# Zero products ahead of the first rows, and row shifts over all 128 rows, in a two-layer CIN kernel

**Profiler page.** The page is one execution under the profiler, slowest core; times in us unless marked ns, Lnnn a source line. Parts: engine busy times, 40 slices in busy tenths (PEclk is TensorE's granted clock), DMA queues, the critical chain, the costliest instruction groups (busy, mean ns, idle before and its releaser), DMA issues.

```text
span 1652.0 us, 19906 instructions
## 1 busy us (share of the span) xinstructions
PE 1639.0 (99%) x7204; PEld 868.8 (53%) x7204; DVE 1565.0 (95%) x464; ACT 1173.0 (71%) x1318; POOL 1555.8 (94%) x706
## 2 busy tenths in 40 slices
PE   8999999999999999999999999999999999999998
PEld 3445545555455455455555554554555545545542
DVE  5799999999999999999999999999999999999977
ACT  2577776777777777767777777777677777777752
POOL 3699999999999999999999999999999999999984
PEclk9999999999999999999999999999999999999999
DMA  8786567676567665676665676656767667766433
GB/s 208 188 191 155 137 154 178 148 164 149 141 166 172 162 152 140 154 178 148 163 150 141 169 172 160 154 138 153 177 149 163 150 144 166 172 160 154 114 77 79
DMA packets 78083, 255.67 MB, mean 155 GB/s; under 512 B 14496, under 2 KB 15648, under 8 KB 77856
## 3 DMA queue, kind: packets, MB, share of 16 engines
q1 hardware_dynamic: 77840, 254.34, 64.8%
q10 hardware_dynamic: 144, 0.07, 0.0%
HBM read 136.38 MB, written 0.52 MB: 83 GB/s over the span
## 4 chain that ended last, share of the span: by engine, by line
PE 97%; DVE 1%; ACT 1%; POOL 1%; issue 0%; DMA 0%; ACTq 0%
PE z L683 54%; PE z L653 26%; PE z L662 13%; PE z L638 2%; PE z L615 2%; DVE pairs L501 1%; POOL low L447 1%; PE coarse_ps L595 0%; ACT high L810 0%; DMA x_fine<-xT 0%; PE z L603 0%; ACT h_base L821 0%; DVE pairs L520 0%; ACT pairs L768 0%; ACT coarse_ps L787 0%
## 5 line engine op out<-in xcount | busy, mean ns | idle before, releaser
L447 POOL TENSOR_TENSOR low<-pairs,high 128x1024 fp32r<-128x1024 f32 x488 | 1156.3, 2391 | 32.8 <-ACT high L810 32.8
L520 DVE TENSOR_TENSOR pairs<-x_fine,coarse_ps 128x3072 f32<-128x3072 f32 (+1 forms) x256 | 977.7, 3860 | 9.0 <-PE z L683 8.6
L683 PE MATMUL z<-pairs,w 128*64 128x512 f32 x4096 | 895.4, 595 | 0.7 <-DVE pairs L520 0.7
L810 ACT ACTIVATE high<-pairs 128x1024 fp32r<-128x1024 f32 x488 | 501.5, 1053 | 284.1 <-DVE pairs L501 180.0
L683 PEld LDWEIGHTS z<-pairs,w 128*64 128x64 f32 x4096 | 289.1, 137 | 574.4 <-issue 572.1
L501 DVE TENSOR_TENSOR pairs<-x_fine,coarse_ps 128x4096 f32<-128x4096 f32 (+1 forms) x124 | 545.7, 4402 | 44.2 <-PE z L662 40.7
L653 PE MATMUL z<-high,w_lo 128*128 128x512 f32 x976 | 380.5, 390 | 0.0
L653 PE MATMUL z<-high,w_hi 128*128 128x512 f32 x976 | 380.5, 390 | 0.0
L461 POOL TENSOR_TENSOR pairs<-x_fine,h_coarse 128x1024 f32<-128x1024 f32 x125 | 298.4, 2387 | 15.1 <-DMA h_coarse<-h_base 9.2
L800 ACT ACTIVATE coarse_ps<-h_coarse 128x1024 f32<-128x1024 f32 x217 | 220.9, 1018 | 75.3 <-DMA h_coarse<-h_base 62.4
L662 PE MATMUL z<-low,w_hi 128*128 128x512 f32 x976 | 242.0, 390 | 2.7 <-POOL low L447 2.7
(11 more groups left out here) (38 smaller groups left out, 262.8 us busy)
## 6 DMA issues: line engine op xcount, KB each, us to landing
h_coarse<-h_base SPq DMA_DIRECT2D x434, 256.0 KB, 4.4
x_coarse<-xT SPq DMA_DIRECT2D x252, 256.0 KB, 6.9
x_fine<-xT SPq DMA_DIRECT2D x128, 256.0 KB, 7.1
x_fine<-xT SPq DMA_DIRECT2D x64, 512.0 KB, 6.7
pairs<-h_base SPq DMA_DIRECT2D x14, 256.0 KB, 5.1
pairs<-w1t SPq DMA_DIRECT2D x8, 256.0 KB, 10.2
w<-w2t SPq DMA_DIRECT2D x1, 1024.0 KB, 7.0
y<-y_sb SPq DMA_DIRECT2D x8, 64.0 KB
```

Source lines behind the costliest of these rows:

```text
L447: nc.gpsimd.tensor_tensor(low1[:, q % PAIRS1, a], pairs1[:, q % PAIRS1, a], high1[:, t % HIGHS].bitcast(fp32), ALU.subtract).then_inc(lo_m ...
L520: nc.vector.tensor_tensor(products2(g)[:, 0:n], x_fine[:, c % FINE, 0:n], spread(s, n), ALU.mult).then_inc(pairs_made, 1)
L683: mm = nc.tensor.matmul(z2[F * h:F * h + F, c % 2], w2[:, NA * b + a, :], products2(g)[:, a, h * HALF:(h + 1) * HALF], start=(b == 0 and a ...
L810: nc.scalar.activation(high1[:, t % HIGHS], pairs1[:, q % PAIRS1, a], ACT.Copy).then_inc(hi_made, 1)
```

**Starting point.**

- median of three runs: 1653.87 us (1653.51 to 1654.09)
- the profiled execution: 1653.83 us, span 1652.0 us
- TensorE (PE) busy: 1639.0 us, 99% of the span
- VectorE (DVE) busy: 1565.0 us, 95%
- GpSimd (POOL) busy: 1555.8 us, 94%
- ScalarE (ACT) busy: 1173.0 us, 71%
- chain that ended last: 97% PE
- DMA, mean: 155 GB/s

**Computes.**

```python
B, F, E = 1024, 64, 32          # x is (B, F, E); H1 = H2 = 64

def cin_layer(x0, hidden, W, b, n_fields, h_prev):
    Wr = W.reshape(W.shape[0], n_fields, h_prev)
    z = einsum('ofh,bef,beh->boe', Wr, x0, hidden) + b[:, None]
    return relu(z)

x0 = transpose(x, (0, 2, 1))
z1 = cin_layer(x0, x0, W1, b1, F, F)              # 128 outputs
direct1, nxt = z1[:, :64, :], z1[:, 64:, :]
z2 = cin_layer(x0, transpose(nxt, (0, 2, 1)), W2, b2, F, 64)
y = sum(concatenate([direct1, z2], axis=1), axis=-1)   # (1024, 128)
```

**Change tried.** VectorE writes zeros to 512 columns of the first pairs tile. When that is done, TensorE multiplies them three times, into the half of the PSUM buffer which the second shift writes later. The shift matrices are widened from 64 to 128 rows, with zeros in the added rows, and the shift products read all 128 partitions of the first fine tile; so they wait for the loads of both of its halves.

```diff
+WARM = 3
...
-        shifts = [y_sb[0:F, P * k:P * k + P] for k in range(2)]
+        shifts = [y_sb[:, P * k:P * k + P] for k in range(2)]
...
+        zeros = pairs1[:, 0, 0, 0:HALF]
+
+        zeros_made = sem("zeros_made")
...
                 nc.gpsimd.memset(shift, 0.0).then_inc(shift_zero, 1)
                 for k in range(3):
                     pool.wait_ge(shift_zero, 3 * n + k + 1)
-                    nc.gpsimd.affine_select(out=shift, in_=shift, compare_op=ALU.not_equal, fill=1.0,
+                    nc.gpsimd.affine_select(out=shift[0:F], in_=shift[0:F], compare_op=ALU.not_equal, fill=1.0,
...
+            nc.vector.memset(zeros, 0.0).then_inc(zeros_made, 1)
 
             dve.wait_ge(first_rows, 16)
...
                     mm = nc.tensor.matmul(coarse_ps[:, q, h * HALF:(h + 1) * HALF], shifts[q],
-                                          x_fine[0:F, 0, 0, h * HALF:(h + 1) * HALF], start=True, stop=True)
+                                          x_fine[:, 0, 0, h * HALF:(h + 1) * HALF], start=True, stop=True)
                 mm.then_inc(shifted, 1)
...
+            pe.wait_ge(zeros_made, 1)
+            for k in range(WARM):
+                nc.tensor.matmul(coarse_ps[:, 1, 0:HALF], zeros[:, 0:P], zeros, start=True, stop=True)
             pe.wait_ge(first_rows, 16)
+            pe.wait_ge(first_fine[0], 16)
             for q in range(2):
                 shift_rows(q)
```

**Estimate beforehand.** TensorE was taken to bound the kernel almost end to end; 6.9 us saved less 1.9 us delay gave 5.0 us, 4.6 after loads, so 1649.3 us was predicted, with 1647.7 to 1652.0 for 8 in 10.

**After the run.** Run time stayed within half a per cent, down by 0.27%.

| | before | after |
|---|---|---|
| median of nine runs each | 1653.51 us | 1648.84 us |
| lowest to highest | 1651.88 to 1654.09 | 1647.57 to 1649.96 |
| span of the profiled execution | 1652.0 us | 1647.0 us |
| TensorE busy | 1639.0 us | 1636.9 us |

The ratio is 0.9973, 95% interval 0.9965 to 0.9981: the kernel became 4.67 us faster, and the profiled span 5.0 us shorter. The lines of the kernel moved: the zero products are L706, the shifts L602 (before L595), the squares L610 (L603), the first products L645 (L638), layer 1's low products L669 (L662), layer 2 L690 (L683).

The account below looks back on a forecast made before the run.

Parts of the forecast that it names:

- TensorE bounds the kernel, so time saved at its front reaches the end: First 44 us: time saved there should reach the end, as the GpSimd wait, 2.7 us, is nearly TensorE's last.
- 128-row products raise the clock, 64-row products don't: Kernel start: 7.19 us of 64-row products left the clock low; it rose some 4.4 us after 128-row products began.
- Products of zeros will do: Idle time before the shifts: three zero products, about 5.1 us from near 1.4 us, raise the clock near 6.
- The sizes: Opening work: shifts lose 3.6 us, squares 0.9, first products 2.4; the zeros delay the shifts by about 1.9 us.
- the forecast sum: End of the first products: 6.9 - 1.9 = 5.0 us earlier.
- Some tenths may go to loads, so 4.6 us instead of 5.0: Behind the first products: loads, whose issue does not move, may take some tenths, leaving 4.6 us.
- the zeros' cost: Ahead of the shifts: zero products ending near 6.3 us delay the shifts by about 1.9 us.
- the gain on the first products: First products, 64 records at 0.43 us at the higher pace: they lose 2.4 us.
- The strongest way to slower: Zeros don't raise the clock; shifts start at 6.5 instead of 4.35, stay slow: 1656.0 us; slower overall given 0.04.

**Why the prediction was right.**

The main cause of the result: TensorE's clock rises before the work that counts instead of within it. In the kernel before, 64-row products opened the work and left the clock at 1.2 GHz until about 18 us; after, products over all 128 rows start at 1.45 us, the clock reaches 2.4 GHz at about 6.1 us, and the first products end at 38.75 instead of 43.48 us. These 4.73 us account for the 4.67 us between the medians: 1653.51 to 1648.84 us, ratio 0.9973 (interval 0.9965 to 0.9981).

The steps of the prediction, one by one:

- **TensorE bounds the kernel, so time saved at its front reaches the end.** Right. The gain is 4.73 us at the end of the first products, 4.75 us at the first layer-2 work behind the GpSimd wait and 4.97 us at the last product. Three more kernels agree. With the zero products alone the first products ended 5.28 us earlier in the traced execution and the median fell by 4.65 us; with the wide shifts alone it was 3.24 and 3.55 us earlier; with the zero products over 64 rows 1.66 and 1.85 us later. A trace is one execution and the median is of many: the traced one of the zeros alone was the fastest of its eight runs (1647.58 us).
- **128-row products raise the clock, 64-row products don't.** Shown by the pair of runs that differ only in the rows of the three zero products. Over 128 rows, with the old narrow shifts, the kernel took 1648.57 us; over 64 rows, 1655.07 us, with 12.3 us of unbroken 64-row work at the lower clock.
- **Products of zeros will do.** Right: the operands of the three products were all zero, and the clock rose in them.
- **The sizes.** Forecast were 3.6, 0.9 and 2.4 us off the shifts, the squares and the first products; measured 3.76, 0.94 and 2.28. The clock was to rise near 6 us and rose at about 6.1. The zeros were to end near 6.3 and cost 1.9 us; in the chain of waits they end at 6.60 and cost 2.25, all six records at their slow 0.86 us. By the start of the first shift record, 6.43 us, the cost is 2.08 and the shifts lose 3.59. In either count the forecast sum was 5.0, and 4.73 came.
- **Some tenths may go to loads, so 4.6 us instead of 5.0.** This deduction did not happen: the wait for GpSimd is 2.7 us in both traces, and nothing was given back behind the first products. It made up for a sum that was 0.27 us too high, since the zeros' cost was set too low and the gain on the first products too high. That the forecast gain of 4.6 us lies so close to 4.67 is luck to that extent.
- **What the prediction did not separate: the two parts.** It put the gain down to the zeros. But the wide shifts alone took 1649.67 us, 3.55 us under the kernel before, with no zero product; the zeros alone took 4.65 us off, the whole change 4.67. So the parts don't add: each gets the clock up, the zeros earlier. Beside the zeros the widening brings nothing that these runs can measure, since the 64-row shifts held the higher clock once it was up (3.63 us for the shifts, 1.06 us for the squares behind them).

The strongest way to slower that was named, zeros that don't raise the clock and leave the shifts late and slow (1656.0 us), did come about in the kernel whose zero products took 64 rows, at 1655.07 us. What decided between the two was the rows and not the zeros.

The Trainium skill, "TensorE: Matmul & The Clock Gate", section "Part 1: The HAM clock gate", says that the lower clock is the default, that activity releases it, and that the point of the rise varies between runs of the same kernel. These traces agree with the first two: every kernel began at the lower pace and rose after work had begun, in the traces of all five kernels 3.2 to 4.7 us after the first 128-row product. No kernel here was traced twice, so the third is borne out only indirectly: the whole change and the zero products alone issue the same six records from 1.45 and 1.46 us on, and their clocks rose at 6.1 and 4.6 us.

**What to carry to other kernels.**

Where TensorE bounds a kernel and waits for its first load, let it multiply something over all 128 rows in that wait: here three zero products of 5.15 us cost 2.25 us of delay and brought 6.98 us back, once per execution. Look first at how many rows the opening products use, because here padding the 64-row products to 128 rows already brought 3.55 us, against 4.67 for the whole change. No run shows what another number of zero products, or a number of rows between 64 and 128, would do. Read the pace from the spacing of weight loads, as the granted clock in the profile's rows doesn't show the slow start: it reads 1.00 until the first entry of the clock record, which starts only with the rise (18.09 us before, 6.13 after).

**What the runs showed of the hardware.**

- A record over 64 of the 128 rows takes as long as one over all of them (0.85 us apart at the lower clock in both), but 12.3 us of such products back to back did not raise the clock from 1.2 GHz. Once it is at 2.4 GHz, 3.63 us of them did not let it fall.
- The granted clock reads 1.00 at the start, though every record there takes twice its later time. Later falls are shown. In the windows of the kernel after (stretch: length, busy us of PE, PEld, DVE, ACT, POOL, then the granted clock, DMA share, GB/s):

```profile
0.00:6.00 6.00, 4.55 (x6) 1.97 (x7) 0.48 (x1) 2.54 (x3) 2.72 (x14) 1.00 0.69 176
...
74.00:76.00 2.00, 0.77 (x2) 0.50 (x2) 2.00 (x2) 1.42 (x3) 2.00 (x2) 0.60 0.00 0
76.00:78.00 2.00, 2.00 (x6) 0.53 (x6) 2.00 (x1) 0.42 (x1) 2.00 (x2) 0.50 0.04 8
78.00:80.00 2.00, 2.00 (x8) 0.63 (x6) 2.00 (x2) 0.33 (x1) 0.70 (x1) 0.50 0.64 164
80.00:82.00 2.00, 2.00 (x10) 0.60 (x8) 2.00 (x1) 2.00 (x3) 1.20 (x1) 0.69 1.00 191
```

- The clock fell to half there at about 74.4 us, within the second of TensorE's two waits for GpSimd (1.06 and 1.59 us, with 0.73 us of work between them), and came back at 81.2. The profiled execution of the kernel before has the same fall at its place, near 79.5 us (first two lines below); in those of the three other kernels (zeros alone, wide shifts alone, zeros over 64 rows), with the same waits (2.6 to 2.7 us in all), the clock stayed at 1.00 (last two lines, of the zeros alone). Why it falls in one execution and not in another stays open.

```profile
78.00:80.00 2.00, 0.40 (x3) 0.02 (x1) 2.00 (x2) 1.98 (x4) 2.00 (x2) 0.88 0.00 0
80.00:82.00 2.00, 2.00 (x4) 0.78 (x6) 2.00 (x2) 1.04 (x2) 2.00 (x1) 0.50 0.03 8
...
74.00:76.00 2.00, 1.33 (x6) 0.64 (x8) 2.00 (x2) 1.92 (x3) 2.00 (x2) 1.00 0.03 8
76.00:78.00 2.00, 2.00 (x12) 0.61 (x10) 2.00 (x1) 0.00 (x0) 2.00 (x2) 1.00 0.00 0
```

- The fall takes no part in the comparison of the two traces before and after, which both have it: 16.45 and 16.27 us for the 64 records behind the wait, where the three other kernels have 7.04 us for 32. But each of those three traces, compared with the trace before, ends its last product about 1.05 us earlier than the end of its first products accounts for, so its span and that of a trace with the fall don't compare directly. The fall seems to come and go between runs of one kernel: a mean granted clock of 0.997, which both traces with the fall have and none without, is on record for 9 of 24 runs of the kernel before, with a median of 1653.50 us against 1652.78 for the other 15.
